# Kernel-feature matmuls of a linear-attention layer in two row halves of the array, with the PSUM banks dealt out anew

## The diff under test

The feature matmuls contract the 64 rows of one head at a time: head 0 of a pair from partitions 0 to 63, head 1 from 64 to 127, each into a bank of its own, with 256 columns each. A block f is four such matmuls instead of two of 512 columns (keys) or four of 256 (queries) over all 128 rows; two blocks are issued together in every fourth slot, into four banks, and one exp covers the two banks of a block (128x1024). The four banks come from elsewhere: CY is one bank for both halves of a step, the context and attention sums (PA) have one bank instead of two, and the output projection uses one bank. The order of the partial products is changed with it, waits on CY now cross from one half to the other, the quotient is taken for each block instead of for two, and the fourth block of keys and queries is evicted by ScalarE with its bias instead of by VectorE. Two early normalisations of the second layer norm move from VectorE to ScalarE.

```diff
 
-    PF = ctx.enter_context(nc.psum_tensor("pf", [128, 1024], F32))
-    PA = ctx.enter_context(nc.psum_tensor("pa", [128, 1024], F32))
-    PC = [ctx.enter_context(nc.psum_tensor(f"pc{i}", [128, 1024], F32)) for i in range(2)]
-    CX = [PC[i][:, 0:512] for i in range(2)]
-    CY = [PC[i][:, 512:1024] for i in range(2)]
-    bX = [PC[0][:, 0:512], PC[0][:, 512:1024]]
-    bY = [PC[1][:, 0:512], PC[1][:, 512:1024]]
-    bZ = [PA[:, 0:512], PA[:, 512:1024]]
+    PF = [ctx.enter_context(nc.psum_tensor(f"pf{i}", [128, 1024], F32)) for i in range(2)]
+    PA = ctx.enter_context(nc.psum_tensor("pa", [128, 512], F32))
+    PX = [ctx.enter_context(nc.psum_tensor(f"px{i}", [128, 512], F32)) for i in range(2)]
+    PY = ctx.enter_context(nc.psum_tensor("py", [128, 512], F32))
+    CX = [PX[i][:, :] for i in range(2)]
+    CY = PY[:, :]
+    bX = [PX[0][:, :], PX[1][:, :]]
+    bY = [PY[:, :], PF[1][:, 512:1024]]
+    bZ = [PA[:, :], PF[1][:, 0:512]]
 
...
-    PLAN_A = [[(0, 1)], [(1, 1)], [(0, 2)], [(1, 2)], [(0, 6)], [(1, 6)], [(0, 5)], [],
-              [(1, 5)], [(0, 7)], [(1, 7)], [(0, 4)], [(1, 4)], [(0, 3)], [(1, 3)], []]
+    PLAN_A = [[(0, 1)], [(0, 2)], [(1, 1)], [(0, 6)], [(1, 2)], [(1, 6)], [(0, 7)], [],
+              [(0, 5)], [(1, 7)], [(0, 3)], [(0, 4)], [(1, 5)], [(1, 4)], [(1, 3)], []]
+    EVICT_A = [[], [(0, 2)], [], [], [(1, 2)], [], [], [],
+               [(0, 7)], [], [(0, 3)], [(0, 4)], [(1, 7)], [(1, 4)], [(1, 3)], []]
     PLAN_B = [[], [], [(0, 1)], [(0, 2)], [], [], [(0, 6)], [(0, 5)],
               [], [], [(0, 7)], [], [], [], [(0, 4)], [(0, 3)]]
 
     PLAN_P = [(0, 0, 4), (0, 4, 8), None, None, (1, 0, 4), (1, 4, 8), None, None,
-              (2, 0, 4), (2, 4, 6), None, (2, 6, 8), (3, 0, 4), (3, 4, 8), None, None]
+              (2, 0, 4), (2, 4, 8), None, None, (3, 0, 4), (3, 4, 8), None, None]
     T_END = 2 * NG + NH + 4
-
-    Y_ON_DVE = (2 * NG + NH, 2 * NG + NH + 1)
...
+    def evictions(T, k):
+        return EVICT_A[k] if T < 2 * NG else plan(T, k)
...
-        def exp(hf):
-            f, h = hf // 2, hf % 2
-            act.wait_ge(s_ft, hf + 1)
-            if hf >= 8:
-                act.wait_ge(s_cx, hf - 7)
-            act.activation(qk[f % 4][:, h * 512:h * 512 + 512], PF[:, h * 512:h * 512 + 512],
-                           AF.Exp).then_inc(s_exp, 1)
+        def exp(f):
+            act.wait_ge(s_ft, 2 * f + 2)
+            if f >= 4:
+                act.wait_ge(s_cx, f - 3)
+            act.activation(qk[f % 4], PF[f % 2][:, :], AF.Exp).then_inc(s_exp, 1)
...
-            elif n == 4 and unit_kind(T) == "v":
+            elif n == 4 and unit_kind(T) != "v":
+                if T < 2 * NG:
+                    dst, bias, s = KT[T // 2 % 2], bkc, b
+                else:
+                    dst, bias, s = KT[(T - 2 * NG) // 2 % 2], bqc, T % 2
+                if T == 0:
+                    act.wait_ge(s_bk, 16)
+                elif T == 2 * NG:
+                    act.wait_ge(s_const, 16 * N_CONST)
+                act.wait_ge(s_c[b][4], T + 1)
+                for jj in range(2):
+                    c = 4 + 2 * s + jj
+                    i_o = act.activation(dst[:, c, 0:256], CX[b][:, jj * 256:jj * 256 + 256],
+                                         AF.Identity, bias=bias[:, c:c + 1], scale=1.0)
+                i_o.then_inc(s_c21[b], 1)
+            elif n == 4:
...
-                if 2 <= T < 2 * NG + 2 + NH:
-                    exp(16 * (T - 2) + k)
+                if 2 <= T < 2 * NG + 2 + NH and k % 4 < 2:
+                    exp(8 * (T - 2) + 2 * (k // 4) + k % 4)
                 for b, n in plan(T, k):
                     snap_ab(T, b, n)
                 if 37 <= T and T - 37 < NH:
                     L = NH + T - 37
                     if k == 1:
                         ln_rstd(L)
-                    if k in (4, 5, 8, 9) and T not in Y_ON_DVE:
-                        if k == 4 and L >= NH + 2:
+                    if k in (6, 7, 10, 11):
+                        if k == 6 and L >= NH + 2:
                             act.wait_ge(s_yst[L % 2], 16 * ((L - NH) // 2))
                             act.wait_ge(s_ysum, 2 * (L - NH - 1))
-                        if k == 4 and L < NH + 2:
+                        if k == 6 and L < NH + 2:
                             act.wait_ge(s_tx[L % 2], 16 * (NH // 2))
-                        apply_y(L, xB[(L - NH) % 4], k - 4 if k < 8 else k - 6)
+                        apply_y(L, xB[(L - NH) % 4], k - 6 if k < 8 else k - 8)
...
+            if n == 4:
+                return
+            row, cols = (4 if n == 7 else 0), (slice(0, 256) if n == 2 else slice(256, 512))
             if n == 2:
                 dve.wait_ge(s_sA[b], T + 1)
-                bank, sn, done = CY[b], snap[b][0], s_c11[b]
+                bank, sn, done = CY, snap[b][0], s_c11[b]
             elif n == 3:
                 dve.wait_ge(s_sB[b], T + 1)
-                bank, sn, done = CY[b], snap[b][1], s_c12[b]
-            elif n == 7:
+                bank, sn, done = CY, snap[b][1], s_c12[b]
+            else:
                 dve.wait_ge(s_c[b][5], T + 1)
                 dve.wait_ge(s_sC[b], T + 1)
-                bank, sn, done = CY[b], snap[b][2], s_c22[b]
-            else:
-                bank, sn, done = CX[b], None, s_c21[b]
+                bank, sn, done = CY, snap[b][2], s_c22[b]
             if n != 7:
                 dve.wait_ge(s_c[b][n], T + 1)
             for jj in range(2):
                 c = 2 * s + jj + row
                 half = slice(jj * 256, jj * 256 + 256)
-                if sn is None:
-                    i_o = dve.tensor_scalar(dst[:, c, cols], bank[:, half], bias[:, c:c + 1],
-                                            None, ALU.add)
-                else:
-                    i_o = dve.scalar_tensor_tensor(dst[:, c, cols], bank[:, half],
-                                                   bias[:, c:c + 1], sn[:, half],
-                                                   ALU.add, ALU.add)
+                i_o = dve.scalar_tensor_tensor(dst[:, c, cols], bank[:, half],
+                                               bias[:, c:c + 1], sn[:, half],
+                                               ALU.add, ALU.add)
...
-            src = PA[:, (P % 2) * 512:(P % 2) * 512 + 260]
+            src = PA[:, 0:260]
             acc = ctxacc[:, p * 260:(p + 1) * 260]
-            dve.wait_ge(s_cx, 4 * P + 4)
+            dve.wait_ge(s_cx, 2 * P + 2)
...
-        def quotient(j):
-            u, jj = j // 4, j % 4
-            att = PA.rearrange("p (b x) -> p b x", x=512)[:, :, 0:260].rearrange(
-                "p b (r f) -> p b r f", f=65)
-            dd = dq[j % 2]
-            dve.wait_ge(s_cx, 2 * FB + 4 * j + 4)
-            c0 = mark(dve.tensor_scalar(dd[:, 0:8].rearrange("p (b r) -> p b r", r=4),
-                                        att[:, :, :, 64], 1e-6, None, ALU.add))
+        def quotient(f):
+            u, p = (f - FB) // 8, f % 8
+            att = PA[:, 0:260].rearrange("p (r f) -> p r f", f=65)
+            dd = dq[f % 2]
+            dve.wait_ge(s_cx, f + 1)
+            c0 = mark(dve.tensor_scalar(dd[:, 0:4], att[:, :, 64], 1e-6, None, ALU.add))
             dve.wait_ge(s_d, c0)
-            c1 = mark(dve.reciprocal(dd[:, 8:16], dd[:, 0:8]))
+            c1 = mark(dve.reciprocal(dd[:, 4:8], dd[:, 0:4]))
             dve.wait_ge(s_d, c1)
-            if jj == 0 and u >= 2:
+            if p == 0 and u >= 2:
                 dve.wait_ge(s_ta[u % 2], 16 * (u // 2))
             dve.tensor_tensor(
-                attk[u % 2][:, jj * 512:(jj + 1) * 512]
-                .rearrange("p (b r k) -> p b r k", b=2, k=64),
-                att[:, :, :, 0:64],
-                dd[:, 8:16].rearrange("p (b r) -> p b r", r=4).to_broadcast([128, 2, 4, 64]),
-                ALU.mult).then_inc(s_qt, 1)
+                attk[u % 2][:, p * 256:(p + 1) * 256].rearrange("p (r k) -> p r k", k=64),
+                att[:, :, 0:64], dd[:, 4:8].to_broadcast([128, 4, 64]), ALU.mult
+            ).then_inc(s_qt, 1)
...
-            dve.scalar_tensor_tensor(dst, (CX if half == 0 else CY)[1], 1.0, dst,
+            dve.scalar_tensor_tensor(dst, CX[1], 1.0, dst,
...
-                for b, n in plan(T, 2 * i) + plan(T, 2 * i + 1):
+                for b, n in evictions(T, 2 * i) + evictions(T, 2 * i + 1):
...
-                    residual(u_p, {0: 0, 2: 1, 5: 2, 6: 3}[i])
+                    P = 4 * (T - 2) + i // 2 - 1
+                    if 0 <= P < FB // 2:
+                        context_add(P)
+                        if P >= 8 * (NG - 1):
+                            context_final(P - 8 * (NG - 1))
+                if FB <= 8 * (T - 2) + i - 2 < 2 * FB:
+                    quotient(8 * (T - 2) + i - 2)
+                if proj and i in (0, 2, 4, 6):
+                    residual(u_p, {0: 0, 2: 1, 4: 2, 6: 3}[i])
...
-        def feat_k(hf):
-            f, tt = hf // 2, hf % 2
+        def feat_k(f):
```

(197 more changed lines are left out.)

## What the kernel has to compute

```python
# x: (8, 8192, 1024), one batch element per core; H = 16 heads of DH = 64, F = 256 features
h = layernorm(x)
q, k, v = [(h @ W + b).reshape(b_, n, H, DH) for W, b in ((Wq, bq), (Wk, bk), (Wv, bv))]
q_prime = exp(einsum('bnhd,df->bnhf', q, wq_feat))     # DH = 64 is contracted
k_prime = exp(einsum('bnhd,df->bnhf', k, wk_feat))
D_inv   = 1 / (einsum('bnhf,bhf->bnh', q_prime, k_prime.sum(axis=1)) + 1e-6)
context = einsum('bnhf,bnhd->bhfd', k_prime, v)
out     = einsum('bnhf,bhfd,bnh->bnhd', q_prime, context, D_inv)
x = x + out.reshape(b_, n, H * DH) @ Wproj + bproj
# then x = x + FFN(layernorm(x)): one expert of 8 per sequence, 1024 -> 4096 -> 1024, relu
```

## Where the time went without the edit

| | |
|---|---|
| median of 3 runs | 2820.61 us (2817.41 to 2915.49) |
| profiled execution | 2819.52 us, span of its slowest core 2818.0 us |
| cores of that execution | 2811.1 to 2818.0 us, granted TensorE clock 0.994 to 0.996 |
| PE busy | 2734.6 us, 97% of the span |
| DVE busy / ACT busy | 1539.8 us, 55% / 1209.9 us, 43% |
| chain that ended last | PE 95% |
| feature matmuls of keys (L1181) | x512 of 128x512, 193.2 us busy |
| feature matmuls of queries (L1225) | x1024 of 128x256, 193.3 us busy |
| context and attention matmuls | L1201, L1245: 128x65, eight for each block f |
| exp (L542) | x1024 of 128x512, 596 ns each |

### Its profile

One profiled execution on the slowest core, in us unless ns is written; L12 is line 12 of the kernel. 1 busy time (PEld: TensorE's weight loads), 2 busy tenths in 40 slices (PEclk: granted clock), 3 DMA queues, 4 the chain that ended last, 5 costly groups with the idle time before them and its releaser, 6 DMA issues.

```text
span 2818.0 us, 57806 instructions; the slowest of 8 cores (2811.1 to 2818.0 us)
## 1 busy us (share of the span) xinstructions
PE 2734.6 (97%) x18338; PEld 1526.1 (54%) x18338; DVE 1539.8 (55%) x3103; ACT 1209.9 (43%) x2109; POOL 552.3 (20%) x306
## 2 busy tenths in 40 slices
PE   3999999999999999979999999999999999999999
PEld 2666666667777777634444444444444444444444
DVE  5666666556666666765655455455643333333333
ACT  2777777776777777634444444444300000000000
POOL 1111111003444454441000000000022121112211
PEclk9999999999999999989999999999999999999999
DMA  9755555466677777586462444255855554454443
GB/s 191 201 143 144 145 142 141 100 143 186 208 217 225 217 222 222 173 210 157 120 150 90 113 119 118 85 135 130 197 174 180 180 179 174 170 176 169 167 171 124
DMA packets 349664, 458.64 MB, mean 163 GB/s; under 512 B 210352, under 2 KB 282304, under 8 KB 337088
## 3 DMA queue, kind: packets, MB, share of 16 engines
q1 hardware_dynamic: 327568, 395.41, 47.2%
q0 software_dynamic: 12592, 25.97, 6.0%
q10 hardware_dynamic: 9216, 33.56, 2.9%
HBM read 249.64 MB, written 180.36 MB: 153 GB/s over the span
## 4 chain that ended last, share of the span: by engine, by line
PE 95%; DMA 2%; DVE 1%; issue 1%; ACT 1%; SPq 0%; DVEq 0%; ACTq 0%; POOL 0%; POOLq 0%
PE pc L1379 23%; PE pc L1308 13%; PE pc L1424 12%; PE pc L1434 12%; PE pc L1326 8%; PE pc L1300 7%; PE pf L1225 4%; PE pa L1434 4%; PE pa L1379 4%; PE pf L1181 4%; PE pa L1245 2%; PE pa L1201 2%; DMA arena<-x 1%; ACT arena L542 1%; SPq L324 0%
## 5 line engine op out<-in xcount | busy, mean ns | idle before, releaser
L542 ACT ACTIVATE arena<-pf 128x512 bf16<-128x512 f32 x1024 | 601.3, 596 | 265.8 <-PE pf L1225 153.0
L1379 PE MATMUL pc<-arena 128*128 128x512 bf16 x3072 | 685.3, 380 | 9.5 <-DMA arena<-w,idxh 7.8
L1379 PEld LDWEIGHTS pc<-arena 128*128 128x128 bf16 x3072 | 300.3, 98 | 373.2 <-issue 12.2
L1308 PE MATMUL pc<-arena 128*128 128x256 bf16 x3584 | 464.6, 273 | 35.3 <-DMA arena<-arena 33.2
L1308 PEld LDWEIGHTS pc<-arena 128*128 128x128 bf16 x3584 | 349.8, 98 | 100.6 <-issue 36.8
L1121 DVE SCALAR_TENSOR_TENSOR arena<-pc,arena 128x512 f32<-128x512 f32 x192 | 132.8, 692 | 419.5 <-PE pc L1424 263.9
L1434 PE MATMUL pc<-arena 128*128 128x512 bf16 x1536 | 342.3, 379 | 2.9 <-DMA arena<-w,idxw 2.4
L1424 PE MATMUL pc<-arena 128*128 128x512 bf16 x1536 | 342.2, 379 | 1.9 <-DVE arena L1121 1.9
L1018 DVE SCALAR_TENSOR_TENSOR arena<-pc,arena 128x512 bf16<-128x512 f32 x256 | 176.8, 691 | 287.0 <-ACT arena L635 162.4
L1597 POOL TENSOR_TENSOR arena<-arena,ctxT 128x1024 f32<-128x1024 f32 x64 | 152.3, 2401 | 600.7 <-DMA arena<-x1scr 587.8
L1326 PE MATMUL pc<-arena 128*128 128x512 bf16 x1024 | 265.7, 379 | 0.7 <-DVE arena L859 0.4
(11 more groups left out here) (107 smaller groups left out, 2833.1 us busy)
## 6 DMA issues: line engine op xcount, KB each, us to landing
arena<-x SPq DMA_DIRECT2D x64, 1024.0 KB, 6.2
hscr<-arena SPq DMA_DIRECT2D x128, 512.0 KB, 3.0
arena<-hscr SPq DMA_DIRECT2D x64, 1024.0 KB, 5.5
x1scr<-arena SPq DMA_DIRECT2D x32, 1024.0 KB, 4.4
out<-arena ACTq DMA_DIRECT2D x64, 512.0 KB, 4.3
arena<-x1scr SPq DMA_DIRECT2D x31, 1024.0 KB, 9.4
xqscr<-arena SPq DMA_DIRECT2D x16, 1792.0 KB, 7.1
arena<-xqscr SPq DMA_DIRECT2D x16, 1792.0 KB, 9.8
```

The source lines that it names most:

```text
L542: act.activation(qk[f % 4][:, h * 512:h * 512 + 512], PF[:, h * 512:h * 512 + 512], AF.Exp).then_inc(s_exp, 1)
L1308: i_m = pe.matmul(bank[:, jj * 256:(jj + 1) * 256], wt[:, dc, c:c + 128], xt[:, dc, :], start=(first and dc == 0 and jj == 0), stop=(dc == ...
L1379: i_m = pe.matmul(bank, wt[:, dc, :], mv[:, dc, :], start=(first and dc == 0), stop=(dc == 3), skip_group_check=True)
```

## Expected

TensorE was taken to bound both attention stages, so fewer feature columns would save time. 2820.6 us less 28 in the key stage and 7 in the query stage gave 2785 us, range 2740 to 2835.

## Timing with the edit

Run time stayed within half a per cent, up by 0.46%.

The changed kernel takes 2834.39 us (median of 6 runs) against 2821.05 us for the kernel before: ratio 1.0046, 95% interval 1.003 to 1.0062. It is slower by about half a per cent. In the profiled executions the granted clock is nearly the same (0.993 to 0.995 over the cores, 0.994 to 0.996 before).

The account below looks back on a forecast made before the run.

Parts of the forecast that it names:

- TensorE as the bound, and its columns as time: Both attention stages: TensorE, busy 490 us of 490 and 417.69 of 420, sets the pace, so lost columns return as time.
- The row halves at half the columns less a price for each change of mode: Each attention stage: 54 us of feature columns leave; 512 mode changes cost 51 us in all; some 28 us remain.
- The key stage free of other limits: Key stage: ScalarE and VectorE have a quarter of the window free, CY over a microsecond between groups; 28 us booked.
- The query stage keeping 7 of its 28 us: Query stage: the next attention waits on one bank for a late quotient, so only 7 of 28 us are gained.
- a sum of VectorE's work in a step: Query stage: VectorE busy in 68% of a 17.5 us step; quotients add 3 us, the leaving eviction takes off 0.9.
- The way to the other side: Both stages: mode changes cost 87 us against 108; quotients hold TensorE 1.5 us in 32 query steps, 48 us; about 2848 us.
- The feed-forward part staying as it was: Feed-forward part, after the attention stages: its time does not change.

## Afterwards

### Why the prediction was wrong

The main cause: the change dealt attention (the product of the query features with the context) one bank instead of two, so that each block's attention waits until VectorE has taken the quotient (its division) of the block before, where it had been one quotient for every two blocks; and VectorE has statistics and evictions ahead of that quotient in its order. That made the query stage 66 us longer than TensorE's own work (619.4 us, against 553.0 with the quotient cut to one copy), which is more than the 39 us that the change would otherwise save there (592.2 us before). Putting the statistics behind the quotient, with no work left out, took 45 us off the kernel (2833.1 to 2788.5 us, 1.2% faster than before the change).

The forecast was a kernel 36 us faster, 2785 us; it became 12 us slower. That it still ended just inside the stated range of 2740 to 2835 us confirms nothing: the range was wide, and the query stage alone missed its forecast by 34 us.

- TensorE as the bound, and its columns as time: right for the kernel before and for the key stage. TensorE was busy in all of 490 us of the key stage and in 417.69 of 420 us of the query stage before, and undoing the row halves alone lengthened the key stage by 24.7 us and the query stage by 13.9.
- The row halves at half the columns less a price for each change of mode, taken as 0.1 us, 28 us in the key stage: right, with some luck in how close the number came. The stage gave 28.7 us (556.4 to 527.7), but 24.7 of them by the halves and 4.0 by the rest of the change, for which the sum had no term. The timeline shows 0.09 us more ahead of a feature group and 0.11 us more in it. The Trainium skill (TensorEngine Tiling (Array Packing), Key Properties) states the drain; those two numbers agree with it.
- The key stage free of other limits: right but for a few us. TensorE was busy in 486.6 of 490 us there, and with the query stage of before behind it this key stage gave a kernel of 2795 us, 25 us faster than before.
- The query stage keeping 7 of its 28 us: this is the step that failed, a term that was mis-sized. The mechanism was named (one bank, the next attention waits for a quotient that comes late behind statistics and residual), but the 21 us taken off for it were a judgement, set beside a sum of VectorE's work in a step; no row led to them. The measured hold is 66 us, three times that, against a gain of 39 where 28 was booked: the stage lost 27.2 us. The hold does not come from the sum of the work. That sum took a step as 17.5 us, where it was 18.7, and came out near 80% busy; VectorE was busy in 70% of the stage, and 44 us of the stage vanished when the same work stood in another order (619.4 to 575.3 us). What had to be added up was the round from one attention to the next, for example 809.32 to 813.09 us on the timeline, 2.1 us of it between the end of attention and the start of its quotient, against the work that TensorE has in hand between the two.
- The way to the other side, 2848 us, with 48 us of holding and each change of mode at 0.17 us: it had the right mechanism with too little holding (66 us, 2.1 us a step instead of 1.5) and too dear a mode (0.09 and 0.11 us). The two errors offset each other in part, so its number is nearer than its terms.
- The end of the stage was left out. With one projection bank the last six groups of output projections each waited 1.01 us for a residual once no other matmuls lay between, and the tail grew by 13.4 us; with two banks there again 7.6 us came back. Of the rest 5.4 us lie between the last feature and the last attention, where TensorE waited three times, 3.8 us, for a quotient.
- The feed-forward part staying as it was: right, 1562.3 and 1562.6 us.

In sum: forecast -28 and -7; measured -28.7, +27.2, +13.4 and +0.3, with 1.9 us at the start of the key stage and between the stages, which makes the 14.1 us between the two profiled spans (2818.0 and 2832.1 us).

### What to carry to other kernels

When a change pays for more banks in one place with fewer in another, follow the bank that becomes single: write down the round from writer to reader and back, with all that stands ahead of the reader in its engine's order, and set it against the work that the writer has between two uses. A reader that is 70% busy can still hold the writer. Before giving the change up, move work from ahead of the reader's operation to behind it: here that alone, for the statistics, turned 0.5% slower into 1.2% faster. And look at the end of a pipeline by itself, where the work that hid a wait has run out.

### What the runs showed of the hardware

- Two row halves of 64 rows work side by side, and entering and leaving them cost about 0.2 us a round: eight matmuls of 64 rows and 256 columns, in four pairs, took 0.54 us plus 0.09 us ahead of them, against 0.87 us for the same eight over all 128 rows. That is 1.4 times the pace for a group of this size; larger groups between changes were not tried.
- One exp over two banks (128x1024) took 1021 ns against two of 596 ns for the halves, 171 ns less for the pair.
- A dependent chain of three short VectorE operations costs its gaps: the quotient took 0.97 us from start to end for 0.76 us of work (0.15, 0.18 and 0.43 us), and the next matmul of TensorE began 0.25 us after it.
